# Relation one-hots on ScalarE, product registers loaded ahead, and a rearranged prelude in a graph network kernel

**Profiler page.** The page is one execution under the profiler, slowest core; times in us unless marked ns, Lnnn a source line. Parts: engine busy times, 40 slices in busy tenths (PEclk is TensorE's granted clock), DMA queues, the critical chain, the costliest instruction groups (busy, mean ns, idle before and its releaser), DMA issues.

```text
span 2353.3 us, 48672 instructions
## 1 busy us (share of the span) xinstructions
PE 1697.1 (72%) x12351; PEld 1353.9 (58%) x12352; DVE 1616.9 (69%) x4741; ACT 521.5 (22%) x1492; POOL 1514.5 (64%) x1503
## 2 busy tenths in 40 slices
PE   4665566666666666665788888889888986289696
PEld 3444454444554545444676766767677765267575
DVE  7767667666676666766677777777777776736456
ACT  3111111111111111111222222222222222354353
POOL 5777777777777777773777777777777772211010
PEclk8888888788878887887799999999999995589798
DMA  5222222222222222221223333333333330000000
GB/s 124 77 74 77 77 74 75 75 74 75 74 75 74 75 75 75 74 75 37 54 61 65 61 66 62 65 63 63 65 62 66 61 62 14 22 6 11 12 11 16
DMA packets 208346, 141.31 MB, mean 60 GB/s; under 512 B 129566, under 2 KB 184994, under 8 KB 208315
## 3 DMA queue, kind: packets, MB, share of 16 engines
q0 software_dynamic: 58016, 103.25, 17.6%
q1 hardware_dynamic: 149615, 36.49, 7.2%
q10 hardware_dynamic: 684, 1.20, 0.2%
HBM read 132.58 MB, written 8.25 MB: 60 GB/s over the span
## 4 chain that ended last, share of the span: by engine, by line
PE 23%; DVE 21%; issue 21%; POOL 18%; DVEq 9%; DMA 5%; ACT 2%; POOLq 0%; ACTq 0%; PEldq 0%; PEld 0%; SPq 0%
POOL turns L451 12%; PE p L971 6%; POOL early L451 6%; DVEq L310 5%; PE p L833 5%; PE p L825 5%; DMA turns<-table_msg,idx 3%; DVE late L1402 3%; PE p L839 3%; DVE late L1524 3%; DVE turns L1410 2%; DVE shared L1513 2%; PE p L827 1%; DVE early L1426 1%; DMA early<-table_x,idx 1%
## 5 line engine op out<-in xcount | busy, mean ns | idle before, releaser
L451 POOL DMA_INDIRECT early<-table_x,idx x784 | 791.7, 1010 | 244.8 <-issue 227.2
L451 POOL DMA_INDIRECT turns<-table_msg,idx x637 | 619.3, 972 | 195.6 <-issue 187.0
L825 PE MATMUL p<-late 128*125 128x500 bf16 x784 | 301.6, 463 | 254.0 <-DVE turns L1410 244.5
L915 PE MATMUL p<-acc,late 125*128 125x240 bf16 x3675 | 446.5, 281 | 20.6 <-DVE turns L1533 20.5
L915 PEld LDWEIGHTS p<-acc,late 125*128 125x128 bf16 x3675 | 375.1, 104 | 64.4 <-issue 30.6
L833 PE MATMUL p<-turns,early 128*128 128x200 bf16 x2352 | 283.7, 280 | 125.8 <-DMA early<-table_x,idx 125.1
L1524 DVE TENSOR_SCALAR late<-srow,nodes 125x384 bf16<-125x384 f16 x1225 | 319.0, 328 | 45.0 <-issue 39.5
L825 PEld LDWEIGHTS p<-late 128*125 128x125 bf16 x784 | 128.1, 163 | 355.5 <-issue 310.9
L833 PEld LDWEIGHTS p<-turns,early 128*128 128x128 bf16 x2352 | 233.7, 111 | 170.6 <-DMA early<-table_x,idx 152.0
L534 ACT ACTIVATE turns<-p 128x200 f32<-128x200 f32 (+2 forms) x397 | 120.9, 305 | 919.5 <-PE p L833 894.7
L1402 DVE TENSOR_SCALAR late<-iota,turns 128x626 bf16<-128x626 f16 x784 | 256.5, 389 | 78.0 <-issue 47.6
(11 more groups left out here) (192 smaller groups left out, 2003.3 us busy)
## 6 DMA issues: line engine op xcount, KB each, us to landing
early<-table_x,idx POOLq DMA_INDIRECT x784
turns<-in_edge_attr SPq DMA_DIRECT2D x195, 64.0 KB, 1.8
turns<-in_src SPq DMA_DIRECT2D x49, 224.0 KB
turns<-table_msg,idx POOLq DMA_INDIRECT x637, 2.4
table_x<-late SPq DMA_DIRECT2D x5, 420.0 KB
table_att<-shared SPq DMA_DIRECT2D x5, 288.8 KB
x<-in_x SPq DMA_DIRECT2D x1, 1400.0 KB
table_sum<-shared SPq DMA_DIRECT2D x5, 280.0 KB
```

What stands on the lines that cost most here:

```text
L451: pool.indirect_dma_start(rows[:, b, k, 0:TABW[l]] if l > 0 else xrows[:, b, k, :, :].rearrange("p m f -> p (m f)"), None, tables[l].ap(), ...
L825: pe.matmul(bank[:, 0:KEYS - SB], lohot[:, par, k, 0:SB], keyhot[:, par, k, 0:KEYS - SB], start=(k == 0), stop=(k == T - 1))
L915: last = pe.matmul(picked[t], srchot[:, w, t, :], ypieces[:, w, :], start=(w == 0), stop=(w == NW - 1))
```

**Starting point.**

| what | value |
|---|---|
| median of the runs | 2356.5 us |
| profiled execution | 2355.09 us, span 2353.3 us |
| TensorE busy | 1697.1 us (72%) |
| VectorE busy | 1616.9 us (69%) |
| GpSimd busy | 1514.5 us (64%) |
| ScalarE busy | 521.5 us (22%) |
| gathers of the relation pass (L451) | 784, mean 1010 ns |
| granted TensorE clock from 200 to 1000 us | 0.83 of full speed |

**Task.**

```python
def _L0_gnn_ref(x, weight, self_loop_weight, bias, edge_index, edge_type, num_entities):
    hr = jnp.einsum('nd,rdo->rno', x, weight)          # 8 relations
    src, dst = (edge_index[0], edge_index[1])
    msg = hr[edge_type, src]
    agg = jax.ops.segment_sum(msg, dst, num_segments=num_entities)
    out = agg + x @ self_loop_weight + bias
    return jax.nn.relu(out)

x = _layernorm(x + _L0_gnn_ref(x, ..., edge_index, edge_type_8, 3125), axis=-1)
x = _layernorm(x + _L1_gnn_ref(x, edge_attr_32, src, dst, ...), axis=-1)
x = _layernorm(x + _L2_gnn_ref(x, edge_index, ...), axis=-1)
x = _layernorm(x + _L3_gnn_ref(x, edge_index, ...), axis=-1)
```

**Patch.** VectorE no longer builds `rdhot` for a group's own window. ScalarE makes it two groups ahead, in five instructions: four write the distance |column - key| of a quarter to `away`, and one writes max(0, 1 - distance) for all four. The rare further visits of a group keep VectorE's one-hots, in a buffer of their own (`xrdhot`). The registers with the window starts for the product additions are loaded for all four slots ahead of the group whose end they follow. In the prelude ScalarE takes over the eight copies of transposed indices, which now come ahead of x's transposes on TensorE; VectorE takes over the self-loop sums, in several PSUM banks; GpSimd zeroes four fifths of the counts, where it was half.

```diff
-HOTS = 2 * T + 1
+HOTS = T + 1
+POOL_ZEROS = NI * AB * 4 // 5 // 4 * 4
...
+                def relation_onehots(i, b):
+
+                    g = i * SLOTS + b
+                    act.wait_ge(s_par[0], g + 1)
+                    for k in range(T):
+                        act.activation(away[:, k, :], iota16[:, 0:RD], ACT.Abs, bias=parg[:, b, 2, k:k + 1], scale=-1.0
+                                       ).then_inc(s_rdhot, 1)
+                    act.wait_ge(s_rdhot, i * (SLOTS * (T + 1)) + (b * (T + 1) + T))
+                    act.activation(rdhot[:, b % 2, :, :], away[:, :, :], ACT.Relu, bias=ones[:, 0:1], scale=-1.0
+                                   ).then_inc(s_rdhot, 1)
...
                         relation_sums(i, b)
+                        if following:
+                            relation_onehots(*ahead)
...
+            act.wait_ge(s_tr, 1)
+            from_bank(srcT, p3)
+            from_bank(par[:, 1, :, :], p3)
+            act.wait_ge(s_tr, 2)
+            from_bank(dstT, p2)
+            act.wait_ge(s_tr, 3)
+            from_bank(par[:, 2, :, :], p1)
+            act.wait_ge(s_x_in, TURN)
             x_piece(0, 0)
...
+                    pe.wait_ge(s_rdhot, i * (SLOTS * (T + 1)) + (b + 1) * (T + 1))
+                    sum_rows(p2[:, par, 0:RD], b, rdhot[:, par, :, :]).then_inc(s_visit[0], 1)
...
-                    onehots(b % 2, parg[:, b, 0, :], parg[:, b, 1, :], parg[:, b, 2, :], s_hot[0])
+                    onehots(b % 2, parg[:, b, 0, :], parg[:, b, 1, :], None, s_hot[0])
...
+                    if previous is not None:
+                        firsts = load_firsts(previous)
...
-                def products(i):
+                def products(i, firsts):
 
                     dve.wait_ge(s_wsum, i + 2)
                     for b in range(SLOTS):
-                        first = load_packed(dve, i * SLOTS + b) % PACK
                         dve.wait_ge(s_wadded, i * SLOTS + (SLOTS + b))
-                        add_products(within(first), p3[:, 0, b * VW:(b + 1) * VW]).then_inc(s_wadded, 1)
+                        add_products(within(firsts[b]), p3[:, 0, b * VW:(b + 1) * VW]).then_inc(s_wadded, 1)
...
+                for c in range(NC):
+                    dve.wait_ge(s_prod[0], c + 1)
+                    dve.tensor_scalar(accT[:, c * CH * WIN:(c + 1) * CH * WIN].rearrange("p (j n) -> p j n", j=CH),
+                                      flat(self_bank[c]).rearrange("p (j n) -> p j n", n=P)[:, 0:CH, 0:WIN],
+                                      b0col[:, 0:1], None, ALU.add).then_inc(s_prod_read[0], 1)
```

More of the change, by code:

```diff
@@ L154, in resgnn @@
         xsums = carve(turns, P, at + 2 * T * RD * 2 + SLOTS * RD * 4, RD, F32)
+        away = carve(turns, P, at + 2 * T * RD * 2 + (SLOTS + 1) * RD * 4, T * RD, BF16).rearrange("p (k n) -> p k n", k=T)
         xleft = [carve(turns, WIN, at + 2 * NG * T * 4, CH * F, F32).rearrange("p (j f) -> p j f", j=CH)]
@@ L166, in resgnn @@
         yleft = carve(accb, WIN, NW * PIECES * 2, CH * HID, F32).rearrange("p (j f) -> p j f", j=CH)
+        xrdhot = carve(late, P, 2 * T * (KEYS + 1) * 2 + 2 * T * (SB + 1) * 2, T * RD, BF16).rearrange("p (k n) -> p k n", k=T)
         xpieces = carve(late, WIN, 0, NW * 3 * F, BF16).rearrange("p (w m f) -> p w m f", w=NW, m=3)
@@ L208, in resgnn @@
         dense_bank = [p2[0:WIN, j % 2, :] for j in range(CH)]
+        self_bank = [p1, p3, p2, p1, p2]
         pair_bank = [flat(t)[0:SB, 512 - (KEYS - SB):512 + SB] for t in (p0, p1)]
@@ L220, in resgnn @@
         s_xpout = sem("x_pieces_stored")
-        s_sources = sem("sources_in_place")
+        s_rdhot = sem("relation_onehot_steps")
         s_zread = sem("relation_sums_read")
@@ L235, in resgnn @@
         s_reach = sem("reaches_found")
-        s_w1_read = sem("transposed_weights_read")
+        s_banks = sem("transposed_indices_read")
         s_tr = sem("setup_transposes")
@@ L420, in _ @@
             pool.memset(middle[:, :], -float(MID)).then_inc(s_const, 1)
-            half = (NI * AB) // 8 * 4
-            pool.memset(counts[:, 0:half].bitcast(I32), 0).then_inc(s_zeroed, 1)
+            pool.memset(counts[:, 0:POOL_ZEROS].bitcast(I32), 0).then_inc(s_zeroed, 1)
             def first_remainder(c):
@@ L568, in relation_sums @@
                             ).then_inc(s_zread, 1)
+                def relation_onehots(i, b):
[7 more added lines that the diff above has]
+                                   ).then_inc(s_rdhot, 1)
                 def iteration(i, more):
                     for b in range(SLOTS):
-                        if b < SLOTS - AHEAD or more:
-                            ahead = (i, b + AHEAD) if b < SLOTS - AHEAD else (i + 1, b + AHEAD - SLOTS)
+                        following = b < SLOTS - AHEAD or more
+                        ahead = (i, b + AHEAD) if b < SLOTS - AHEAD else (i + 1, b + AHEAD - SLOTS)
+                        if following:
                             slot_indices(0, ahead[0] * SLOTS + ahead[1], ahead[1])
@@ L577, in iteration @@
                         relation_sums(i, b)
-                act.wait_ge(s_sources, 1)
+                        if following:
+                            relation_onehots(*ahead)
+                act.wait_ge(s_banks, 2)
                 for b in range(AHEAD):
@@ L584, in relation_pass @@
                     slot_keys(0, b)
+                    relation_onehots(0, b)
                 with act.Fori(0, NI - 1) as i:
@@ L658, in _ @@
             warm(ACT.Copy)
-            act.wait_ge(s_x_in, TURN)
             def x_piece(m, c):
@@ L674, in chunk_transposed, with from_bank @@
                         flat(p0).rearrange("p (j n) -> p j n", n=P)[:, 0:CH, 0:WIN]).then_inc(s_xts[0], 1)
[L676 to L681, removed]
+            def from_bank(to, bank):
+                for h in range(2):
+                    to_sbuf(to[:, h * HG:(h + 1) * HG, :].rearrange("p g k -> p k g"),
+                            bank[:, h, 0:T * HG].rearrange("p (k g) -> p k g", k=T)).then_inc(s_banks, 1)
+            act.wait_ge(s_tr, 1)
[6 more added lines that the diff above has]
+            act.wait_ge(s_x_in, TURN)
             x_piece(0, 0)
@@ L687, in _ @@
                 x_piece(1, c)
-                chunk_transposed(c)
-                x_piece(2, c)
                 if c > 0:
-                    self_sums(c - 1)
-            self_sums(NC - 1)
+                    x_piece(2, c - 1)
+                    chunk_transposed(c - 1)
+            x_piece(2, NC - 1)
+            chunk_transposed(NC - 1)
             relation_pass()
@@ L828, in count_pairs, with sum_rows @@
                                   keyhot[:, par, k, KEYS - SB:KEYS], start=(k == 0), stop=(k == T - 1))
-                def sum_rows(to, b, par):
+                def sum_rows(to, b, kinds):
                     for k in range(T):
                         for m in range(3):
-                            last = pe.matmul(to, xrows[:, b, k, m, :], rdhot[:, par, k, :],
+                            last = pe.matmul(to, xrows[:, b, k, m, :], kinds[:, k, :],
                                              start=(k == 0 and m == 0), stop=(k == T - 1 and m == 2))
@@ L860, in group @@
                     pe.wait_ge(s_zread, i * SLOTS + (b + 1))
-                    sum_rows(p2[:, par, 0:RD], b, par).then_inc(s_visit[0], 1)
+                    pe.wait_ge(s_rdhot, i * (SLOTS * (T + 1)) + (b + 1) * (T + 1))
+                    sum_rows(p2[:, par, 0:RD], b, rdhot[:, par, :, :]).then_inc(s_visit[0], 1)
                     with pe.If(visits > 1):
@@ L868, in group @@
                             count_pairs(par)
-                            sum_rows(p3[:, 1, 0:RD], b, par).then_inc(s_xvisit[0], 1)
+                            sum_rows(p3[:, 1, 0:RD], b, xrdhot).then_inc(s_xvisit[0], 1)
                             pe.wait_ge(s_xz, pe.snap(beyond))
@@ L986, in self_products @@
                 pe.wait_ge(s_xts[0], c + 1)
-                if c > 0:
-                    pe.wait_ge(s_prod_read[0], c)
                 for j in range(CH):
-                    last = pe.matmul(win(p1, j)[:, 0:WIN], wself[:, :], (xT, sT)[c % 2][:, j, 0:WIN],
+                    last = pe.matmul(win(self_bank[c], j)[:, 0:WIN], wself[:, :], (xT, sT)[c % 2][:, j, 0:WIN],
                                      start=True, stop=True)
@@ L996, in transpose_weights @@
                 pe.wait_ge(s_w_in, 16 * 9)
-                pe.wait_ge(s_w1_read, 3)
+                pe.wait_ge(s_prod_read[0], 2)
                 pe.transpose(win(p3, 0)[:, 0:HID], w1raw[:, 0:F], ident[0:HID, 0:HID])
@@ L1017, in spread_reaches @@
                 pe.wait_ge(s_reach, 1)
-                pe.wait_ge(s_w1_read, 2)
+                pe.wait_ge(s_banks, 6)
                 for r in range(3):
@@ L1027, in _ @@
             pe.wait_ge(s_const, 2)
+            transpose_indices(1, 1, p3)
+            transpose_indices(2, 0, p2)
+            transpose_indices(3, 2, p1)
             pe.wait_ge(s_x_in, TURN)
```

(54 more changed lines are left out.)

**After the run.** The edit saved 1.2% of the run time.

The kernel after takes 2329.15 us (median of 4 runs, 2327.25 to 2332.5) against 2356.7 us of the kernel before in the same runs: ratio 0.9883, 95% interval 0.9864 to 0.9902, 27.6 us faster by the medians. It lies in the predicted range, 9 us above the predicted time.

The account below looks back on a forecast made before the run. The prediction took GpSimd's issue of gathers to bound the relation pass. From 2356.5 us it subtracted 31 us for freed gathers and 6 us for the prelude, giving about 2320 us, range 2298 to 2347.

Parts of the forecast that it names:

- 784 x 0.065 us x 60% = 31 us: Relation pass: gathers at 0.945 us each would save 51 us; 60 per cent counted, as other one-hots may hold some gathers.
- the prelude's term: Prelude: ScalarE makes the eight index copies before x's pieces and loses self-loop sums; first gather estimated 6 us earlier.
- bound by GpSimd's issue of gathers, not by the engines whose work is moved: Relation pass, about 47 to 1080 us: gathers of 1010 ns with a fixed idle step of about 0.30 us set the time.
- The end of the gather seems tied to theirs: Relation pass: a gather of 1.57 us, against 0.94 us undisturbed, seemed held until VectorE's relation one-hots ended.
- That the register loads count only as far as they free GpSimd: Relation pass: register loads hidden in product additions save time only by freeing GpSimd; no size of their own given.
- That ScalarE's new work fits: Relation pass: five more ScalarE instructions per group, estimated 2.2 to 2.7 us, fit in 4.6 us of idle time.
- the way to a slower kernel by late indices: Relation pass: index copies queued behind new one-hots cost 0.3 us per group, 59 us, about 2378 us; slower given 0.06.
- the first theory: Relation pass: GpSimd's gathers set the time, and VectorE's instructions stretch them; no single size given.

**Why the predicted time was right, and where the mechanism was wrong.**

The main cause: the change took register loads and one-hots out of a loop of VectorE and TensorE that set the pace of most of the relation pass before. GpSimd's queue of 784 gathers, with a fixed step of 0.30 us between two, sets it after, at a mean of 972 ns per gather where it was 1010 ns. The pass fell from 1030.27 to 1000.64 us. Of the chain of work that ended last (each step followed back to what released it) the gathers had 12.9% in the pass before and have 48.7% after, and TensorE's wait for VectorE's one-hots between 200 and 1000 us fell from 177.2 to 16.1 us. Around the pass the prelude became 3.7 us longer and the rest 0.8 us shorter: 26.7 us between the two profiled spans, 27.6 us between the medians.

The prediction counted 784 x 0.065 us x 60% = 31 us for gathers freed from the relation one-hots, and the gathers took 29.6 us less. That these agree is luck in good part. About half of the 29.6 us (13.6 us, with the new prelude in front) came with the registers, which had no term of their own, and most of the other half by another instruction than the one named. The 9 us by which the time was missed are about the 9.7 us by which the prelude's term was.

- **"bound by GpSimd's issue of gathers, not by the engines whose work is moved": wrong for the kernel before, right for the kernel after.** In both traces GpSimd is never idle for more than 0.32 us between two gathers, which the prediction took for the bound. But in 32 of the 48 stretches from one iteration's product additions to the next, the chain of the kernel before has no gather in it: it goes through VectorE's one-hots and register loads and TensorE's matmuls. With the source one-hots made by another instruction, in the kernel before alone, no gather past the first eight was stretched by 0.2 us (mean 948 ns), and yet that kernel took 2375.34 us: GpSimd then waited up to 2.90 us for indices, and an iteration took 21.16 us, against 21.03 us before. So the two limits lay at almost the same place, and shorter gathers alone bought nothing. By an estimate from that run they could have brought at most about 11 of the 29.6 us. That the stretches held the gathers at the loop's pace without a wait fits these rows, but is not shown.

- **"The end of the gather seems tied to theirs", the relation one-hots: wrong, the step behind the 31 us.** The long gather that was read so (1.57 us, ending 0.04 us ahead of the relation one-hots) also began 0.08 us ahead of the source one-hots, a single instruction of VectorE with two tensor inputs in SBUF. The kernel after has the same 1.57 us with no relation one-hots on VectorE. In the kernel before the 56 gathers that ran beside relation one-hots and no source one-hots had 2.4 us of extra in all, none over 0.08 us; those in the two phases against the source one-hots had 35.0 of the 49.5 us. With the source one-hots made by four instructions of one tensor input, the kernel after took 2312.61 us with a mean gather of 952 ns, and none stretched by 0.2 us after the first eight. So most of the extra came from the source one-hots, which the change doesn't touch. The Trainium skill, page "SBUF — State Buffer", section "Who interferes with whom", says that an instruction of VectorE with two inputs in SBUF contends with one of GpSimd that reads SBUF; these traces agree, in two phases of 0.30 and 0.62 us (the gathers' indices lie in SBUF; that the issue reads them at that moment is not shown).

- **That the register loads count only as far as they free GpSimd: wrong.** With the relation one-hots put back on VectorE and the registers still loaded ahead the kernel took 2343.68 us. Its pass was 13.6 us shorter than before (the new prelude was in front of it too), TensorE waited 30.2 us for the relation one-hots where it was 177.2 us, and the gathers had 49.0% of the pass's chain. So the loads shortened the loop of VectorE and TensorE, of which the chain of the kernel before shows them as a part (11.8% of the pass). In the iteration looked at VectorE idled 0.64 to 0.71 us ahead of each product addition before, and 0.18 to 0.19 us between them after.

- **How the one-hots brought the rest.** Moving them as well took another 16.0 us off the pass, now by shorter gathers (992 to 972 ns). From the kernel before to the kernel after the gathers stretched by over 0.5 us fell from 44 to 3 (27.6 to 1.9 us), those by 0.30 us rose from 34 to 58 (10.2 to 17.3 us), and the small extras of all others fell from 11.7 to 1.8 us. Four unused one-hots put back on VectorE in SBUF brought the time to 2343.59 us with 25 long stretches; unused instructions of more time that read PSUM brought it to 2335.39 us with 9. Which phases a pass falls into could not be worked out in advance, and why it fell into the better ones stays open.

- **"I estimate 6 us earlier" for the prelude: wrong in sign.** The index copies on ScalarE were put ahead of the pieces of x. They had to wait for the index loads and the transposes, ran from 18.70 us on, and the first piece of x, made at 15.97 us before, was made at 24.30 us; the faster chain behind it gave back 4.9 of these 8.3 us. The first gather came at 50.47 in place of 46.77 us. With the old prelude in front of the new pass the kernel took 2327.33 us against 2329.15 us, a difference that the runs don't resolve.

- **That ScalarE's new work fits: right.** Four distances take 1.50 us and the fifth instruction 0.96 us per group, 2.46 us where 2.2 to 2.7 were estimated, and gathers never waited for a copy of indices beyond their fixed step. So the way to a slower kernel by late indices did not come about; its 2378 us (2356.5 + 59 - 31 - 6) keep both savings, while the contention that was to stay as well would have made it about 2409 us. The Trainium skill, page "ScalarE: Activation LUTs", section "Table sets: the hidden batching unit", says that cheap functions such as abs, relu and copy are in every table set; the trace agrees, with 15 table loads after as before and none in the relation pass.

- **What the prediction lacked: the second limit.** The same exchange of the source one-hots that made the kernel before slower took the kernel after from 2329.15 to 2312.61 us. The change thus moved two limits that lay close to each other, and the first theory, that the gathers alone decide, holds only with the second one out of the way. TensorE's mean granted clock between 200 and 1000 us also rose, from 0.83 to 0.88; at 0.84 the kernel after with the exchange is the fastest of all, so the clock doesn't carry the gain, but its share in the loop of the kernel before wasn't measured.

**What to carry to other kernels.**

Where one engine issues a long queue of transfers without a wait, compare the length of one issue alone with its mean: the difference times the count is the most that can be won from the engines beside it (51 us here), and far less if another loop lies close behind. Follow the chain that ended last through the stage too: here the queue was never idle, and yet the chain went mostly through two other engines. Before naming the instruction that stretches an issue, set several stretched and several unstretched ones against all instructions that run at the time, for two that always follow each other look alike. And look how near the next limit is, by exchanging the suspect alone: a queue that never waits may still be only a little slower than another loop.

**What the runs showed of the hardware.**

The stretch of a gather by the two-input instruction is all or nothing and depends on hundredths of a microsecond. In the kernels before and after together all 85 gathers that began 0.23 to 0.25 us after its start took about 0.30 us longer. Of those that began ahead of it by 0.04 to 0.06 us none was stretched (121), and of those ahead by 0.07 to 0.09 us all but one of 47 by 0.6 us or more. Instructions with one tensor input and a scalar per partition, with 626, 200 or 126 columns, ran beside gathers with extras of at most about a tenth of a microsecond in most cases, and of at most 0.17 us after the first eight gathers of the kernel after with its source one-hots made in that way. Eight stretched gathers of the kernel before began 1.04 us or more ahead of the source one-hots, longer than an undisturbed gather takes, and what held these stays open.
